# A decoder layer on one core: feed-forward weights loaded and cast later, through five buffers instead of eight

## The edit

The weights come in nine lots of 512 columns instead of eight, through five tiles (two of the token-row tiles, the tanh tile and the two hidden tiles). SyncE's queue issues the first five lots after the first load of token rows, and the other four after the second, each as soon as the cast that frees its tile is done. GpSimd's casts are placed one behind each mask: five in the second sequence and four in the third. The first context and `b_vo` go to SyncE's queue as well. Token rows 0 to 2 and the first copy of a weighed sum no longer wait for the casts.

```diff
--- before.py
+++ after.py
@@ -28,9 +28,12 @@
 PROBS = 3
 ROWS = 5
 KK = HK // 2
-LOTS = 8
+LOTS = 9
+HOMES = 5
 EARLY_MASKS = 3
-CASTS_AT = 6.4
+FFN_AT = 14.5
+CASTS_AT = 19.35
+CONTEXT_AT = 2.5
 ONES_AT = {"s1": 3.4, "c1": 3.5, "c0": 3.6}
 
 
@@ -81,7 +84,10 @@
     for b, t in ONES_AT.items():
         put(t, "ones", b, 0, 0)
     for lot in range(LOTS):
-        put(CASTS_AT + lot / 10, "cast", "", lot, 0)
+        later = 0 if lot < HOMES else 8
+        put(FFN_AT + later + lot / 100, "ffn", "", lot, 0)
+        put(CASTS_AT + later + lot % HOMES, "cast", "", lot, 0)
+    put(CONTEXT_AT, "context", "", 0, 0)
     for kind in "sc":
         for n, t0 in starts[kind].items():
             for pair in range(PAIRS):
@@ -296,14 +302,10 @@
         weight_lot = {w: flat_probs[:, i * WCOLS:(i + 1) * WCOLS] for i, w in enumerate(WEIGHTS[:6])}
         weight_lot["cv"], weight_lot["co"] = flat(hidden[0]), flat(hidden[1])
         gu, dn = flat(gate_up), flat(down_w)
-        FFN_LOTS = [(flat(rows[0]), w_down[:, 512:1024], dn[:, 512:1024]),
-                    (flat(o_un), w_gate_up[:, 2048:3072], gu[:, 2048:3072]),
-                    (flat(o_tok), w_down[:, 0:512], dn[:, 0:512]),
-                    (flat(rows[1]), w_gate_up[:, 0:512], gu[:, 0:512]),
-                    (flat(rows[2]), w_gate_up[:, 512:1024], gu[:, 512:1024]),
-                    (flat(rows[3]), w_gate_up[:, 1024:1536], gu[:, 1024:1536]),
-                    (flat(rows[4]), w_gate_up[:, 1536:2048], gu[:, 1536:2048]),
-                    (flat(tanh), w_down[:, 1024:1536], dn[:, 1024:1536])]
+
+        homes = [flat(t) for t in (rows[3], rows[4], tanh, hidden[0], hidden[1])]
+        FFN_LOTS = [(homes[at % HOMES], w_gate_up[:, at * 512:(at + 1) * 512] if at < 6 else w_down[:, (at - 6) * 512:(at - 5) * 512],
+                     gu[:, at * 512:(at + 1) * 512] if at < 6 else dn[:, (at - 6) * 512:(at - 5) * 512]) for at in range(LOTS)]
 
         def feature_rows(dram, n):
             return dram.rearrange("(n p) c -> n p c", p=P)[n]
@@ -360,6 +362,19 @@
                                              tile[place][:, s, :].bitcast(f32)).then_inc(sem["stacked_" + b], 16)
                 if kind == "ones":
                     ones(sp, what)
+                if kind == "context":
+                    landing(sp, "ctx", 0)
+                    sp.dma_start(b_vo[:], bias_vo).then_inc(arrived["bias_vo"], 16)
+                if kind == "ffn":
+                    lot, part, _ = FFN_LOTS[n]
+                    if n >= HOMES:
+                        freed = ("cast", "", n - HOMES, 0)
+                        sp.wait_ge(sem["ffn_made"], AFTER[freed, "ffn_made"])
+                    elif n == 2:
+                        sp.wait_ge(consts_made, 1)
+                    elif n >= HOMES - 2:
+                        sp.wait_ge(sem["prepared_later"], TOTAL["prepared_later"])
+                    sp.dma_start(lot.bitcast(i32), part).then_inc(arrived[f"ffn{n}"], 16)
                 if kind == "maxima":
                     sp.wait_ge(sem["drained"], AFTER[step, "drained"])
                     for s in range(2):
@@ -369,7 +384,7 @@
                 if (kind, what) == ("weigh", "s") and i == 0:
                     if n >= ROWS:
                         sp.wait_ge(sem[f"stored{n % ROWS}"], AFTER[("norm", "y", n - ROWS, 0), f"stored{n % ROWS}"])
-                    else:
+                    elif n >= ROWS - 2:
                         sp.wait_ge(sem["ffn_made"], TOTAL["ffn_made"])
                     sp.dma_start(rows[n % ROWS][:], token_rows(x, n)).then_inc(sem[f"loaded_rows{n % ROWS}"], 16)
                 if (kind, what) == ("norm", "y"):
@@ -591,14 +606,8 @@
                                 nc.scalar.dma_start(stacks[b][row:row + HD, :, :].bitcast(f32),
                                                     dst[:, 1, :].bitcast(f32)).then_inc(sem["stacked_" + b], 16)
                     if step == ("project", "sk", 0, 0):
-                        landing(nc.scalar, "ctx", 0)
                         act.wait_ge(ones_set, 1)
                         ones(nc.scalar, "s0")
-                        for m, (lot, src, _) in enumerate(FFN_LOTS):
-                            if m == len(FFN_LOTS) - 1:
-                                act.wait_ge(consts_made, 1)
-                            nc.scalar.dma_start(lot.bitcast(i32), src).then_inc(arrived[f"ffn{m}"], 16)
-                        nc.scalar.dma_start(b_vo[:], bias_vo).then_inc(arrived["bias_vo"], 16)
                 if (kind, what) == ("value", "sv"):
                     act.wait_ge(sem["made"], AFTER[step, "made"])
                     if n == 0:
@@ -607,8 +616,6 @@
                                    bank.rearrange("p (t h d) -> p t h d", t=TT, h=HEADS)).then_inc(sem["drained_act"], 1)
                 if kind == "weigh":
                     act.wait_ge(sem["summed"], AFTER[step, "summed"])
-                    if (what, n, i) == ("s", 0, 0):
-                        act.wait_ge(sem["ffn_made"], TOTAL["ffn_made"])
                     nc.scalar.copy(o_un[:, i, :], summed[:, i % 2, :]).then_inc(sem["unweighed"], 1)
                 if kind == "exps":
                     width = 2 * SEQ if what == "c" else SEQ + P
```

## What the kernel has to compute

```python
def _L0_ffn_ref(x, w_gate, w_up, w_down):
    wg = _dequant(w_gate, x.dtype)      # w_int * (1 / 127)
    wu = _dequant(w_up, x.dtype)
    wd = _dequant(w_down, x.dtype)
    gate = jnp.einsum('bsd,hd->bsh', x, wg)
    up = jnp.einsum('bsd,hd->bsh', x, wu)
    h = jax.nn.silu(gate) * up
    return jnp.einsum('bsh,dh->bsd', h, wd)
x = _layernorm(x + _L0_attn_ref(x, L0_attn_w_qkv, L0_attn_w_o), axis=-1)
x = _layernorm(x + _L0_xattn_ref(x, ctx_1024, ctx_1024, ...), axis=-1)
x = _layernorm(x + _L0_ffn_ref(x, L0_ffn_w_gate, L0_ffn_w_up, L0_ffn_w_down), axis=-1)
```

## The kernel as it stood

| what | value |
|---|---|
| time, median of 3 runs | 910.77 us (910.5 to 912.32) |
| the profiled execution | 911.84 us, span 909.9 us |
| mean granted TensorE clock | 0.933 |
| TensorE busy (matmul) | 783.7 us, 86% |
| VectorE busy | 567.7 us, 62% |
| ScalarE busy | 404.7 us, 44% |
| GpSimd busy | 382.2 us, 42% |
| DMA moved | 73.80 MB |

### Its profile

One profiled execution on the slowest core, in us unless ns is written; L12 is line 12 of the kernel. 1 busy time (PEld: TensorE's weight loads), 2 busy tenths in 40 slices (PEclk: granted clock), 3 DMA queues, 4 the chain that ended last, 5 costly groups with the idle time before them and its releaser, 6 DMA issues.

```text
span 909.9 us, 19045 instructions
## 1 busy us (share of the span) xinstructions
PE 783.7 (86%) x7648; PEld 624.7 (69%) x7648; DVE 567.7 (62%) x933; ACT 404.7 (44%) x617; POOL 382.2 (42%) x619
## 2 busy tenths in 40 slices
PE   3668777889999999899998989999989988878875
PEld 3534556567777777778787777777777867656765
DVE  1243446577777777667777777777775676666452
ACT  2113342555454545454545555454544453555320
POOL 3502423043535353535445453535343457213444
PEclk9565879899999999999999999999997999999997
DMA  8970365575666657274746555556655463350000
GB/s 184 212 99 2 77 91 77 81 107 71 96 83 102 87 79 110 49 117 60 118 72 109 76 97 77 90 83 104 85 80 74 60 106 58 60 60 3 12 12 24
DMA packets 72727, 73.80 MB, mean 81 GB/s; under 512 B 8192, under 2 KB 66368, under 8 KB 72640
## 3 DMA queue, kind: packets, MB, share of 16 engines
q1 hardware_dynamic: 70304, 68.63, 49.5%
q10 hardware_dynamic: 2336, 3.95, 2.1%
HBM read 17.43 MB, written 4.19 MB: 24 GB/s over the span
## 4 chain that ended last, share of the span: by engine, by line
PE 62%; DVE 16%; POOL 8%; DMA 5%; ACT 4%; issue 4%; SPq 2%; POOLq 0%; DVEq 0%; ACTq 0%
PE general L386 15%; PE general L538 10%; PE summed L491 9%; DVE row_max L681 9%; PE general L548 6%; PE logit L473 4%; PE score L446 4%; PE score L459 4%; PE score L448 3%; PE general L507 2%; PE score L450 2%; DMA stack_ks<-p_lo 2%; ACT probs L619 2%; POOL rows L798 2%; POOL t_lo_ctx L763 1%
## 5 line engine op out<-in xcount | busy, mean ns | idle before, releaser
L681 DVE TENSOR_REDUCE row_max<-score 128x4 f32<-128x1024 f32 (+1 forms) x251 | 274.1, 1092 | 172.3 <-PE score L459 106.9
L619 ACT ACTIVATE probs<-logit 128x768 f32<-128x768 f32 (+1 forms) x250 | 229.1, 916 | 190.8 <-PE logit L473 189.1
L778 POOL TENSOR_SCALAR_AFFINE_SELECT probs<-probs 128x512 f32<-128x512 f32 x128 | 81.7, 643 | 187.3 <-ACT probs L619 187.2
L538 PE MATMUL general<-t_hi_x,gate_up 128*128 128x256 f32 x384 | 97.7, 293 | 2.6 <-DVE t_lo_x L655 2.1
L538 PE MATMUL general<-t_lo_x,gate_up 128*128 128x256 f32 x384 | 93.4, 282 | 0.0
L612 ACT COPY o_un<-summed 128x256 f32<-128x256 f32 x128 | 47.8, 373 | 92.5 <-PE summed L491 91.1
L538 PEld LDWEIGHTS general<-t_hi_x,gate_up 128*128 128x128 f32 x384 | 73.5, 191 | 4.6 <-DVE t_lo_x L655 2.3
L386 PE MATMUL general<-t_hi_x,w_hi 128*128 128x256 f32 x192 | 61.9, 322 | 16.5 <-POOL t_lo_x L763 13.4
L448 PE MATMUL score<-stack_ks,stack_qs 48*128 48x128 f32 x230 | 39.3, 339 | 40.7 <-DVE row_max L681 31.3
L538 PEld LDWEIGHTS general<-t_lo_x,gate_up 128*128 128x128 f32 x384 | 73.7, 192 | 0.0
L491 PE MATMUL summed<-probs,values_c 128*32 128x256 f32 x960 | 64.0, 385 | 8.4 <-ACT probs L619 8.4
(11 more groups left out here) (129 smaller groups left out, 1910.0 us busy)
## 6 DMA issues: line engine op xcount, KB each, us to landing
stack_qs<-p_hi SPq DMA_DIRECT2D x66, 128.0 KB, 4.2
stack_ks<-p_hi SPq DMA_DIRECT2D x66, 128.0 KB, 4.2
stack_qc<-p_hi SPq DMA_DIRECT2D x60, 128.0 KB, 4.2
stack_kc<-p_hi SPq DMA_DIRECT2D x60, 128.0 KB, 4.2
stack_qs<-p_lo SPq DMA_DIRECT2D x34, 128.0 KB, 4.9
stack_ks<-p_lo SPq DMA_DIRECT2D x34, 128.0 KB, 5.1
rows<-x_dram SPq DMA_DIRECT2D x16, 256.0 KB, 5.3
y_dram<-rows SPq DMA_DIRECT2D x16, 256.0 KB, 2.2
```

The lines of the kernel that those rows point to most:

```text
L538: last = nc.tensor.matmul(two(bank)[:, c, :], gate_up[:, int(kind == "up"), k, h * P:(h + 1) * P], part[:, k, :], start=(k == 0 and part i ...
L619: nc.scalar.activation(probs[:, PAIR_AT[step], :, 0:width], sides[SIDE[step]][:, :, 0:width], ACT.Exp, scale=CROSS_SCALE if what == "c" el ...
L681: nc.vector.tensor_reduce(dst, src, AX, ALU.max, negate=True).then_inc(sem["row_max"], 1)
L778: nc.gpsimd.affine_select(out=blocks, in_=blocks, compare_op=ALU.is_ge, fill=0.0, base=0, pattern=[[0, 2], [0, 2], [1, P]], channel_multip ...
```

## Measured

Faster: a run takes 0.72% less time than it did.

The changed kernel takes 905.06 us (median of 4 runs, 902.95 to 905.91) against 911.27 us of the kernel before (4 runs, 910.5 to 912.32). The ratio is 0.9928, with a 95% interval of 0.9907 to 0.9949: faster by 6.2 us. Its profiled execution took 902.95 us, span 901.2 us, the fastest of the four, so the two traces lie 8.7 us apart, 2.5 us more than the medians do.

What follows compares the result with a forecast made beforehand. The prediction took full DMA queues with stack copies to bound the first 60 us, and TensorE the rest. Sum: 910.8 - 6.5 (bytes) + 0.5 (casts) - 1.5 (clock) = 903.5 us approximately, range 895 to 909.5 us.

Steps and rivals of the forecast that it cites:

- The start is bound by DMA, and the chain runs through stack copies: First 60 us: TensorE is not the limit; stack copies wait in full DMA queues, 10.39 us and 7.87 us.
- 6.5 us for the bytes: First 60 us: 2.36 MB of weights leave, so the first maxima copy moves from 58.1 us to about 52.
- between 2 and 10.8 us: First 60 us: bounds for the weights' worth, at 125 GB/s for what remains and at the mixed 219 GB/s.
- The lower bound of 2 us: 20 to 60 us: the remaining 4.75 MB at 125 GB/s take 38 us, so at least 2 us go.
- The context and `b_vo` cost the same on either queue: First 60 us: both loads stay in this stretch, on SyncE's queue; no gain or charge was counted.
- The first five lots land free of charge: 70 to 80 us: DMA is idle when these weight lots should land; charge none.
- The other four: After the first five: the last four weight lots meet stack copies again; no charge.
- 0.5 us for the casts among the masks: Masks of sequences 1 and 2: nine casts, 5.6 us of mostly idle GpSimd, were charged 0.5 us.
- 1.5 us back from the clock: 50 to 80 us: a shorter TensorE gap could restore the clock sooner, for some 5 us; 1.5 us put in.
- The shift reaches the end: After the start: TensorE is the limit, so the time gained at the start should last to the end.
- The way to slower that was named: Start returns 2 us at most, GpSimd waits for late lots, nine casts delay masks 0.62 us each: about 914 us; slower 0.07.

## Afterwards

### Why the prediction was right in size, and where a term was not

The kernel became faster by 6.2 us (905.06 against 911.27 us), where 7.3 us were forecast, inside the range that was given. (The forecast's own terms add up to 903.3 us and not to the 903.5 that were stated.) The main cause is the one that was named: 2.36 MB of feed-forward weights no longer share full DMA engines in the first 50 us with the stack copies (the copies between tiles that stack the parts of queries and keys), so that the last row of ones lands earlier, and VectorE's first copy of the maxima, which waits for it, starts at 51.7 us instead of 58.3. With the same bytes loaded early again beside everything else of the change, that copy started at 58.2 us and the kernel took 912.96 us, a ratio of 1.0011 to the kernel before.

Point by point:

- The start is bound by DMA, and the chain runs through stack copies. Right. With the bytes back the two long waits for stack tiles at the start came back, 10.86 and 8.19 us against 10.39 and 7.87 before the change; with eight issues of only 64 KB in all back on ScalarE, the copy of the maxima started at 52.7 us, and with nine early casts back on GpSimd at 50.9 us. Neither ScalarE's issue time, worth at most 1.0 us, nor the casts, worth nothing that the trace shows, had held the start.
- 6.5 us for the bytes. The size was right (6.6 us), and there was luck in it: it had been chosen between 2 and 10.8 us and not derived. The runs show how to: 2.36 MB take 6.5 us (58.2 less 51.7), which is 363 GB/s. With half of each load back 4.0 of the 6.5 us were back; with 16 columns of each 1.0 us was, so that the issues may have a part in it. From 56 to 58 us, where five of the moved lots had the engines nearly to themselves, they went at 323 GB/s at a share of 0.96. The lower bound of 2 us supposed that the stack copies' own 125 GB/s would hold for everything that was left. It held for the copies, nearly: 131 and 140 GB/s at a share of 1.10 and 1.07. But the loads had not been free beside them: their time came on top of that of the copies. The Trainium skill, DMA: Bandwidth & Descriptors, section Bandwidth, has 341 GB/s for a load of 1 MB and 425 GB/s for one of 16 MB from HBM into 128 partitions, issued from GpSimd; this case's 363 GB/s, with eight loads of 256 or 512 KB issued from ScalarE, lies between them.
- The context and `b_vo` cost the same on either queue. Right within what can be told: with both back on ScalarE's queue the kernel took 905.88 us, a ratio of 0.993 to the kernel before, though a reduction on VectorE shortly behind the start (the 13th of its 256 row maxima, at 58 us in the changed kernel) came 1.4 us later. The Trainium skill, DMA: Bandwidth & Descriptors, section Queues, rings and completion order, says that SyncE's and ScalarE's queues each have one ring on each of the same 16 DMA engines; by that rule a move between the queues frees no engine. The traces agree in that the engines were full either way: the share is 1.12 from 20 to 30 us, behind their issue on ScalarE's queue, and 1.07 from 30 to 40 us, where SyncE issues them.
- The first five lots land free of charge. Right, and earlier than said: they were issued from 54.39 us, and from 62 to 84 us the DMA engines were as good as idle. The other four, of which it was said that they meet stack copies again at no charge, were issued at 85.1, 85.7, 89.4 and 95.1 us; from 53 to 95 us no transfer stands in the chain of waits.
- 0.5 us for the casts among the masks. Too much, if anything: with each of them done three times the kernel took 904.41 us, and at 134 us, behind the last cast, it still led the kernel before by 7.0 us. GpSimd waited for exponentials after most casts.
- 1.5 us back from the clock, from a shorter gap in TensorE's work. This step failed, and already at the gap: TensorE's long idle time before the first exponentials was 5.59 us after and 5.45 us before, and only one of 2.25 us ahead of it was gone. The granted clock was still 0.50 from 50 to 90 us, with TensorE busy for 7.95, 9.57 and 10.00 us of the last three tens. By the means from 90 to 100 us, 0.95 and before the change 0.71, it rose at about 91 us where it had risen at about 96: 5 us earlier, with work that ran 6.6 us earlier. In the profiled execution the changed kernel's lead (by how much the same instruction starts earlier than before the change) grew by 1.9 us between 90 and 142 us, but the medians, 6.2 us apart, have none of it over the 6.6 us of the start. With nine casts put back early, a kernel that started alike lost 3.9 us of its lead by 230 us, at a granted clock of 0.80 against 0.93 from 100 to 125 us and 0.73 against 0.86 from 150 to 175 us. Such differences came in either direction, and no run ties them to the change.
- The shift reaches the end. Right: from 142 us on the lead is 8.4 to 8.8 us in every part of the trace, so the work behind that takes as long as before and merely begins earlier.

The way to slower that was named, late lots and delayed masks in GpSimd's fixed order, did not happen: no cast waited for its data, and where a mask came right behind a cast (at 100.31 us in the changed kernel) nothing was lost that the lead shows.

What stays open is what makes the clock fall at one place in one profile and at another in the next; no run here separates that from the exact times of the work.

### What to carry to other kernels

Where the DMA engines show a share of about 1, count a transfer that nobody needs yet at its own rate from memory, bytes over some 360 GB/s here, and move it behind the first hand-over that the start waits for; the GB/s of the stretch misleads, as the on-chip copies here fill the same engines at 125 to 140 GB/s. Move its follow-up work to a place where its engine waits for something else in each period, and test the slack by doing the work three times. A shift of the start is best read at an event shortly behind it: later on, single traces here moved by 2 to 5 us against each other, in stretches in which their granted clocks differed too.

### What the runs showed of the hardware

- Copies between tiles on the chip, with 1 KB packets, filled the 16 DMA engines at 125 to 140 GB/s; 2.36 MB of loads from memory that ran among them made the start 6.5 us longer (363 GB/s), and the stretch showed 219 GB/s at the same share of 1.1. Loads nearly alone on the engines went at 323 GB/s at a share of 0.96.
- From the idle gap on, in the changed kernel, TensorE stayed at the lower of its two clocks (1.2 of 2.4 GHz) for some 40 us, although it was busy for 9.57 us from 70 to 80 us and for all of the ten from 80 to 90 us; it reached a mean of 0.95 from 90 to 100 us.
- The casts of 128x512 from int32 took 0.61 us on GpSimd, a subtraction of two tiles of the same size 1.28 us.
